# Layer-norm transposes folded into the probability transposes of a decoder block's cross-attention steps

## The chip, the cores and the metric

The kernel is one program on one core of a Trainium2 chip. The metric is device time in microseconds, the median of several runs. One execution was also profiled; its time stands apart from the median, and both are given below.

The core has a matrix engine (TensorE, in the profile PE for matmuls and PEld for weight loads), VectorE (DVE), ScalarE (ACT), GpSimd (POOL), and SyncE (SP), which issues the DMAs here. Each works through its own list of instructions in order. Between engines the order is kept by semaphores: an instruction adds to one when it is done (`then_inc`), and another engine waits until it has reached a value (`wait_ge`).

## What is computed

A pre-norm decoder block over 16 sequences of 128 tokens, width 256, in float32: windowed self-attention with 8 heads, cross-attention with 16 heads of 64, and a feed-forward part with ternary weights and a layer norm in its middle.

```python
x = x + _L0_attn_ref(_layernorm(x, axis=-1), L0_attn_Wqkv, L0_attn_Wout)
x = x + _L0_xattn_ref(_layernorm(x, axis=-1), ctx_1024, ctx_1024, L0_xattn_w_q, L0_xattn_w_k, L0_xattn_w_v, L0_xattn_w_o)
x = x + _L0_ffn_ref(_layernorm(x, axis=-1), L0_ffn_W_fc, L0_ffn_ln_w, L0_ffn_ln_b, L0_ffn_W_proj)
```

## The kernel before

The 16 sequences are worked on in 8 groups of two. A first phase (A) does self-attention for all groups. The second phase, with which the change deals, runs steps i = 0 to 7, each a software pipeline: cross-attention (X) of group i, the projections of group n = i + 1, the first half of the feed-forward part (C) of group m = i - 1 and the second half of group mo = i - 2. A last part, without a successor group, is written out by itself (i = 7). All order is written by hand, per engine: `b_step` exists once for TensorE (L800), once for ScalarE (L1171), once for VectorE (L1526) and once for GpSimd (L1799). Steps 0 to 2 are written out; steps 3 to 6 are a hardware loop on TensorE (L873) and ScalarE, steps 3 to 5 on VectorE and GpSimd.

The cross-attention of a group has four blocks w of four heads in two row sets. On TensorE `b_group(i, w)` (L783) first multiplies the transposed probabilities of the block before by the values (`av`, L428, eight products into `ps_o`, two matmuls each in the trace, L434), then transposes the probabilities of block w (`tr`, L438: 16 tiles of 64 rows, L445, alternately the low rows into `ps_t[0]` and the high rows into `ps_t[1]`). Low and high tiles use different rows of the array and start a few nanoseconds apart; the text calls two such tiles a pair. In groups 1 and 3 the feed-forward part's activations of group mo follow in the same way (`c_tr_64`, L605, into `ps_p`, tile line L610). The waits of all these transposes (`tr_waits`, `c_tr_waits`) are put into `av` as `next_waits`, ahead of its last two products. Afterwards come the scores of another block (`b_s`, L549, line L562), and projections: `b_q`, `b_k`, `b_v` into the two `ps_p` banks, `b_out` and `c_out` into `ps_x`.

The layer-norm transposes (`ln_transposes`, L411) turn the normalised rows `xn` of two sequences in four tiles of 128 x 128 into `ps_x` (line L415). In a step there are two such places: group n of X after the values `b_v` (L813), between groups 0 and 1, and group m of C (L832) ahead of group 2. ScalarE then copies `ps_x` rounded (`x_hi`, L936) and VectorE writes the remainder (`x_lo`, L1288); after that `ps_x` is free for the next writer. On ScalarE the copy of C stands at L1192 of its step, ahead of `o_hi(X, i, 1)` and `pt_copy(X, i, 2)`; on VectorE its remainder stands at L1559, ahead of `o_lo(X, i, 1)`.

A key copy `b_k(n, 3)` on VectorE (L1416, line L1419) empties the second `ps_p` bank ahead of the feed-forward transposes of group 3, and raises `kd_ready`. GpSimd normalises the probabilities (L1704). In step 1, `gamma_total` (L766) follows the X transposes and waits for VectorE's masks (`X.masked`).

Of the kernel before, what the change touches and what calls it, by code (L numbers as in the profile page):

```python
# [24 lines left out]
P = 128  # L25
B, T, D = 16, 128, 256
NB = 2
# [43 lines left out]
class Phase:  # L71


    def __init__(self, sem, norm, tag, units, tiles=0):
        self.norm = norm
        self.U = units
        self.T = tiles

        self.stats_done = sem(tag + "_stats_done")
        self.aggr_done = sem(tag + "_aggr_done")  # L80
        self.vareps_done = sem(tag + "_vareps_done")
        self.rstd_ready = sem(tag + "_rstd_ready")
        self.xn_ready = sem(tag + "_xn_ready")
        self.lnt_done = sem(tag + "_lnt_done")
        self.xh_ready = sem(tag + "_xh_ready")
        self.xl_ready = sem(tag + "_xl_ready")
        self.pj_ready = sem(tag + "_pj_ready")
        self.out_ready = sem(tag + "_out_ready")
        self.resid_done = sem(tag + "_resid_done")
# [91 lines left out]
def decoder_program(nc, x_d, ctxT_d, wqkv_d, wout_d, wx_d, wfcT_d, wprojT_d, lnw_d, lnb_d, const_d, out_d):  # L181
    with ExitStack() as ctx:
# [16 lines left out]
        def sem(name):  # L199
            return ctx.enter_context(nc.semaphore(name))  # L200
# [200 lines left out]
        def _(pe):  # L401
# [9 lines left out]
            def ln_transposes(ph, n):  # L411
                pe.wait_ge(ph.xn_ready, n + 1)
                for b in range(NB):
                    for c in range(DC):
                        last = nc.tensor.transpose(ps_x[:, c * GT + b * T:c * GT + (b + 1) * T],  # L415
                                                   ph.norm.xn[:, b, c * P:(c + 1) * P], ident)
                last.then_inc(ph.lnt_done, 1)


# [5 lines left out]
                pe.wait_ge(ph.normed, i * ph.T + 2 * w + 2)  # L425
                wait_if(pe, ph.pt_ready, 2 * (i * ph.W + w))

            def av(ph, i, w, v, next_waits=None):  # L428
                products = ph.products(w)
                for k, (b, head, buf, h, col) in enumerate(products):  # L430
                    if next_waits is not None and k == len(products) - 2:
                        next_waits()
                    half = slice(HD * (head % 2), HD * (head % 2) + HD)
                    last = mm(ps_o[half, col * P:(col + 1) * P], v[:, b, head * HD:(head + 1) * HD],  # L434
                              probT[:, buf, h * P:(h + 1) * P], start=True, stop=True)
                last.then_inc(ph.av_done, 1)

            def tr(ph, i, w):  # L438

# [340 lines left out]
                    last = mm(ps_x[:, 0:D], bl[:, j, :], wpj[:, j, :], start=False, stop=j == FC - 1)  # L780
                last.then_inc(cb_summed, 1)

            def b_group(i, w, mo=None, freed=None, count=None):  # L783

                pi, pw = (i, w - 1) if w else (i - 1, 3)
                first = isinstance(i, int) and i == 0 and w == 0
                def transposes_wait():
                    tr_waits(X, i, w)
                    if mo is not None:
                        c_tr_waits(mo, w // 2, freed, count)  # L790
                if first:
                    transposes_wait()
                else:
                    av_waits(X, pi, pw)
                    av(X, pi, pw, vB, transposes_wait)
                tr(X, i, w)
                if mo is not None:
                    c_tr_64(mo, w // 2)

            def b_step(i, n, m, mo):  # L800

                start = m is None
                b_group(i, 0)
                b_s(i, 2)
                b_v(i, 1, 0)
                b_v(i, 1, 1)
                if start:
                    pe.wait_ge(A.resid_done, G)
                else:
                    pe.wait_ge(X.resid_done, NB * i - 1)  # L810
                if isinstance(m, int) and m == 1:
                    pe.wait_ge(cb_ready, 1)
                ln_transposes(X, n)  # L813
                if isinstance(m, int) and m == 0:
                    gamma_total()
                if mo is None:
                    b_group(i, 1)
                else:
                    b_group(i, 1, mo, X.v_ready, 4 * i + 4)
                if isinstance(m, int) and m == 0:  # L820
                    pe.wait_ge(thr_step, 1)
                b_s(i, 3)
                if not start:
                    pe.wait_ge(X.xl_ready, n + 1)
                    b_out(i - 1, 1)
                for c in range(2):
                    b_q(n, c, (C.hl_ready, 4 * mo + 1) if mo is not None else None)
                for c in range(2):
                    b_k(n, c)
                if m is not None:  # L830
                    pe.wait_ge(X.resid_done, NB * i)
                    ln_transposes(C, m)  # L832
                b_group(i, 2)
                b_s(n, 0)
                for c in range(2, 4):
                    b_q(n, c)
                for c in range(2, 4):
                    b_k(n, c)
                if mo is None:
                    b_group(i, 3)  # L840
                else:
                    b_group(i, 3, mo, X.kd_ready, 3 * n + 3)
                b_s(n, 1)
                if mo is not None:
                    pe.wait_ge(C.xl_ready, m + 1)
                    c_out(mo, 0, ps_x)
                if m is not None:
                    if isinstance(m, int) and m == 0:
                        pe.wait_ge(tern_ready, 2)
                    if mo is not None:  # L850
                        c_fc(m, 0, C.hl_ready, 4 * mo + 3)
                    else:
                        c_fc(m, 0, X.kd_ready, 3 * n + 2)
                if mo is not None:
                    c_out(mo, 1, ps_x)
                if mo is not None:
                    c_fc(m, 1, C.g_ready, 4 * m + 1)
                    pe.wait_ge(C.resid_done, mo + 1)
                elif m is not None:
                    pe.wait_ge(C.xl_ready, m + 1)  # L860
                else:
                    pe.wait_ge(X.xl_ready, n + 1)
                    pe.wait_ge(w2_ready, WP)
                b_out(i, 0)
                if mo is None and m is not None:
                    c_fc(m, 1, C.g_ready, 4 * m + 1)
                for s in range(2):
                    b_v(n, 0, s, (C.g_ready, 4 * m + 3) if m is not None else None)
# [1 line left out]
            b_step(1, 2, 0, None)  # L870
            bias_row()
            b_step(2, 3, 1, 0)
            with pe.Fori(3, G - 1) as i:  # L873
                b_step(i, i + 1, i - 1, i - 2)
            i, z, m, mo = G - 1, G - 1, G - 2, G - 3

# [49 lines left out]
        def _(act):  # L926
# [244 lines left out]
            def b_step(i, n, m, mo):  # L1171
                o_hi(X, i - 1, 3)
                pt_copy(X, i, 0)
                exp(X, i, 4)
                b_v(i, 1, 0)
                b_v(i, 1, 1)
                if n is not None:
                    x_hi(X, n)
                    ctx_hi(n)
                if mo is not None:  # L1180
                    c_hi_64(mo, 0)
                exp(X, i, 5)
                o_hi(X, i, 0)
                pt_copy(X, i, 1)
                exp(X, i, 6)
                if n is not None:
                    b_q(n, 0)
                    b_q(n, 1)
                exp(X, i, 7)
                if n is not None:  # L1190
                    b_k(n, 0)
                x_hi(C, m)  # L1192
                o_hi(X, i, 1)
                pt_copy(X, i, 2)
                if n is not None:
                    b_q(n, 2)
                    exp(X, n, 0)
                    b_q(n, 3)
                    exp(X, n, 1)
                if mo is not None:  # L1200
                    c_hi_64(mo, 1)
                o_hi(X, i, 2)
                pt_copy(X, i, 3)
                if n is not None:
                    exp(X, n, 2)
                table_for(ACT.Gelu)
                c_gelu(m, 0)
                c_gelu(m, 1)
                table_for(ACT.Exp)
                if n is not None:  # L1210
                    exp(X, n, 3)
                    b_v(n, 0, 0)
                    b_v(n, 0, 1)
# [40 lines left out]
        def _(dve):  # L1254
# [271 lines left out]
            def b_step(i, n, n2, m, mo):  # L1526
# [28 lines left out]
                recip(X, i, 7)  # L1555
                if n is not None:
                    b_k(n, 1)
                if not start:
                    x_lo(C, m)  # L1559
                if mo is None and not start:  # L1560
                    ternarise(0)
                o_lo(X, i, 1)
# [7 lines left out]
                if n is not None:  # L1570
                    recip(X, n, 0)
                    b_k(n, 2)
                    b_k(n, 3)
                    recip(X, n, 1)
                if mo is not None:
                    h_lo_64(mo, 1)
# [335 lines left out]
```

## Time and profile before

| what | value |
|---|---|
| median of 3 runs | 516.52 us (516.02 to 516.86) |
| the profiled execution, its own time | 515.45 us |
| its span in the trace | 513.5 us |
| TensorE matmuls busy | 97% of the span |
| TensorE weight loads busy | 88% |
| ScalarE, VectorE, GpSimd busy | 71%, 68%, 49% |
| granted TensorE clock | full (2.4 GHz) throughout |

The span runs from the first instruction's start to the last one's end; the execution's own time is 1.95 us longer. Matmuls are pipelined: one starts while the last is still counted as busy, and their ends are modelled. A busy share of TensorE near 100% therefore says that it was never without work for long, not that it could not be quicker; the distance from start to start tells more. "Idle before" is the time that an engine did nothing before an instruction, followed by the engine, tile and line whose semaphore ended it. "issue" means that the profile shows nothing that it waited for.

### The profile page before, as it was taken

The numbers are of one execution on the slowest core, as the hardware profiler recorded it, in microseconds if no ns is written. First come the engines' busy times: TensorE is split into PE (matmuls) and PEld (weight loads), VectorE is DVE, ScalarE is ACT, GpSimd is POOL, SyncE is SP. The second block draws the span as 40 slices with busy tenths as digits, with TensorE's granted clock in tenths as the row PEclk, the third lists the DMA queues.
The fourth block names the chain that finished last, engine by engine and source line by source line (L and its number), as shares of the span: only waits on it lengthen the run. The fifth ranks groups of instructions, "written<-read, shape, count | busy, mean of one in ns | idle before, by whom it ended". The sixth has DMA issues, their size and how long they took to land.

```text
span 513.5 us, 15014 instructions
## 1 busy us (share of the span) xinstructions
PE 499.8 (97%) x5318; PEld 450.2 (88%) x5318; DVE 347.4 (68%) x1500; ACT 363.4 (71%) x1149; POOL 251.2 (49%) x249
## 2 busy tenths in 40 slices
PE   8879999999999999999999999999999999999997
PEld 8768988998899898898898899899989989988797
DVE  4988877977754453678785576577658557465686
ACT  4277676767776788977776786787777778676832
POOL 2877778677753332322661463345155236333650
PEclk9999999999999999999999999999999999999999
DMA  8501110111010400000000000000002000000001
GB/s 270 186 2 43 44 43 3 42 43 42 1 65 1 160 27 2 22 2 2 22 2 2 1 22 3 0 20 0 0 0 82 0 21 1 0 21 1 1 2 63
DMA packets 11172, 16.23 MB, mean 32 GB/s; under 512 B 752, under 2 KB 9200, under 8 KB 11120
## 3 DMA queue, kind: packets, MB, share of 16 engines
q1 hardware_dynamic: 11120, 15.54, 8.8%
q8 instruction: 32, 0.52, 0.4%
q14 instruction: 20, 0.16, 0.1%
HBM read 13.44 MB, written 2.10 MB: 30 GB/s over the span
## 4 chain that ended last, share of the span: by engine, by line
PE 79%; DVE 9%; ACT 5%; issue 3%; DMA 1%; POOL 1%; SPq 0%; DVEq 0%; ACTq 0%
PE ps_p L407 13%; PE ps_p L409 11%; PE ps_p L408 11%; PE ps_o L434 8%; PE ps_s L562 6%; PE ps_t L445 5%; PE ps_x L407 3%; PE ps_x L408 3%; PE ps_x L409 3%; ACT prob L946 3%; PE ps_p L581 2%; PE ps_p L582 2%; PE ps_x L617 2%; PE ps_x L618 2%; PE ps_p L504 2%
## 5 line engine op out<-in xcount | busy, mean ns | idle before, releaser
L946 ACT ACTIVATE prob<-prob,mx 128x128 f32<-128x128 f32 x384 | 149.1, 394 | 28.1 <-DVE mx L1300 28.1
L1704 POOL TENSOR_TENSOR prob<-prob,rc 128x512 f32<-128x512 f32 x96 | 102.2, 1072 | 114.4 <-DVE rc L1307 112.4
L946 ACT ACTIVATION_READ_ACCUMULATOR prob<-prob,mx 128x1 f32 x384 | 73.9, 192 | 0.0
L928 ACT ACTIVATE probT<-ps_t 128x512 f32<-128x512 f32 x96 | 52.0, 597 | 18.4 <-PE ps_t L445 17.9
L1300 DVE CUSTOM_DVE_ANT_0 prob<-ps_s,mask_c 128x128 f32<-128x128 f32 x256 | 56.7, 286 | 9.0 <-issue 5.8
L1311 DVE TENSOR_TENSOR ol<-ps_o,oh 128x512 fp32r<-128x512 f32 x48 | 32.8, 682 | 29.4 <-ACT oh L928 29.4
L1711 POOL TENSOR_TENSOR ropec<-ropec,ropes 128x256 f32<-128x256 f32 x64 | 46.6, 754 | 4.4 <-DVE ropes L1328 4.4
L1788 POOL TENSOR_TENSOR grstd<-gvareps,neghalf 128x1 f32<-128x1 f32 x16 | 8.8, 552 | 65.8 <-DVE gvareps L1496 65.8
L1792 POOL TENSOR_TENSOR g<-g,lnw_bc 128x1024 f32<-128x1024 f32 x14 | 33.7, 2404 | 8.1 <-DVE g L1501 8.1
L434 PE MATMUL ps_o<-probT,vB 128*64 128x128 f32 x512 | 36.5, 280 | 1.2 <-ACT probT L928 0.8
L407 PE MATMUL ps_p<-ch,w 128*128 128x256 f32 x128 | 36.5, 285 | 0.5 <-ACT q_t L1064 0.4
L407 PE MATMUL ps_p<-xh,w 128*128 128x256 f32 x128 | 36.6, 286 | 0.0
L407 PE MATMUL ps_x<-w,oh 128*128 128x256 f32 x128 | 36.6, 286 | 0.0
L562 PE MATMUL ps_s<-k_t,q_t 64*128 64x128 f32 x512 | 35.6, 279 | 0.2 <-DVE k_t L1419 0.2
L408 PE MATMUL ps_p<-xl,w 128*128 128x256 f32 x128 | 35.7, 279 | 0.0
L409 PE MATMUL ps_p<-xh,w 128*128 128x256 f32 x128 | 35.6, 278 | 0.0
L408 PE MATMUL ps_x<-w,oh 128*128 128x256 f32 x128 | 35.6, 278 | 0.0
L408 PE MATMUL ps_p<-cl,w 128*128 128x256 f32 x128 | 35.6, 278 | 0.0
L409 PE MATMUL ps_p<-ch,w 128*128 128x256 f32 x128 | 35.6, 278 | 0.0
L409 PE MATMUL ps_x<-w,ol 128*128 128x256 f32 x128 | 35.6, 278 | 0.0
L928 ACT ACTIVATE oh<-ps_o 128x512 fp32r<-128x512 f32 x48 | 28.5, 593 | 9.9 <-PE ps_o L434 8.5
L434 PEld LDWEIGHTS ps_o<-probT,vB 128*64 128x64 f32 x512 | 27.2, 136 | 9.0 <-issue 5.6
(253 smaller groups left out, 1659.4 us busy)
## 6 DMA issues: line engine op xcount, KB each, us to landing
stage<-wx SPq DMA_DIRECT2D x8, 512.0 KB, 3.3
craw<-ctxT SPq DMA_DIRECT2D x8, 256.0 KB, 2.6
out<-x_sb SPq DMA_DIRECT2D x7, 256.0 KB, 2.2
x_sb<-x SPq DMA_DIRECT2D x1, 1536.0 KB, 11.2
w1raw<-wqkv SPq DMA_DIRECT2D x2, 512.0 KB, 7.5
fraw<-wfcT SPq DMA_DIRECT2D x1, 1024.0 KB, 4.9
fraw<-wprojT SPq DMA_DIRECT2D x1, 1024.0 KB, 8.8
x_sb<-x SPq DMA_DIRECT2D x2, 256.0 KB, 4.9
```

Source lines behind the costliest of these rows:

```text
L407: mm(out, lh, rh, start=first, stop=False)
L408: mm(out, lh, rl, start=False, stop=False)
L409: return mm(out, ll, rh, start=False, stop=last)
L434: last = mm(ps_o[half, col * P:(col + 1) * P], v[:, b, head * HD:(head + 1) * HD], probT[:, buf, h * P:(h + 1) * P], start=True, stop=True)
L562: last = mm(ps_s[h][:, s * P:(s + 1) * P], q_t[r, pair, b * T:(b + 1) * T], k_t[r, pair, b * T:(b + 1) * T], start=True, stop=True)
L928: return nc.scalar.activation(out, in_, ACT.Copy)
L946: last = nc.scalar.activation(p, p, ACT.Exp, bias=mx[:, t % 4, h:h + 1], scale=-1.0, accum_out=sm[:, t % 4, h:h + 1])
L1300: last = nc.vector.tensor_tensor_reduce(prob[:, t % 4, h * P:(h + 1) * P], bank[:, h * P:(h + 1) * P], masks[:, h, :], -1.0, 3.0e38, ALU.a ...
L1311: tt(ph.pair_heads(ol, w), ph.pair_bank(ps_o), f32(ph.pair_heads(oh, w)), ALU.subtract).then_inc(ph.ol_ready, 1)
L1704: tt(p, p, bcast(rc[:, t % 4, :], P), ALU.mult).then_inc(ph.normed, 1)
L1711: last = tt(mc[:, ab, :], mc[:, ab, :], ms[:, 1 - ab, :], op)
L1792: tt(g[b][:, :], g[b][:, :], lnw_bc[:, :], ALU.mult).then_inc(C.gn_ready, 1)
```

## The change

It touches the cross steps on three engines.

On TensorE, `tr_with_ln` takes the place of `tr` at group 0 (with the layer norm of X) and at group 2 (with that of C). It issues 12 pairs of 64-row tiles: the layer norm's four low tiles beside the first four high tiles of the probabilities, four pairs of probabilities alone, and the last four low tiles of the probabilities beside the layer norm's four high tiles. All eight layer-norm tiles go to `ps_x`. Ahead of the first high one TensorE waits for a new semaphore, `ln_half`, which its own last low one raises. The separate `ln_transposes` go where this is done: for X in steps 1 and 3 to 6, for C in steps 1 to 6. Steps 0 and 2 keep the X transposes as they were (with an increment of `ln_half`), and so does the written-out end with those of C. The waits for `resid_done` and `xn_ready` stand ahead of `tr_with_ln`.

`av` no longer takes `next_waits`: the waits of `tr` stand behind all products, and those of `c_tr_64` stand behind `tr`. The hardware loop of TensorE becomes a loop in Python, so its four steps are written out. On ScalarE `x_hi(C, m)` moves behind `b_q(n, 3)`, on VectorE `x_lo(C, m)` behind `b_k(n, 3)`.

```diff
-            def av(ph, i, w, v, next_waits=None):
-                products = ph.products(w)
-                for k, (b, head, buf, h, col) in enumerate(products):
-                    if next_waits is not None and k == len(products) - 2:
-                        next_waits()
+            def av(ph, i, w, v):
+                for b, head, buf, h, col in ph.products(w):
...
+            def tr_with_ln(ph, i, w, ln, n):
+
+                def block(r, c):
+                    rows, j, h = slice(HD * r, HD * r + HD), c // TH, c % TH
+                    return nc.tensor.transpose(ps_t[r][:, c * HD:(c + 1) * HD],
+                                               prob[rows, (2 * w + j) % 4, h * P:(h + 1) * P], ident[rows, rows])
+
+                def ln_block(r, k):
+                    rows, b, c = slice(HD * r, HD * r + HD), k // DC, k % DC
+                    at = c * GT + b * T + HD * r
+                    return nc.tensor.transpose(ps_x[:, at:at + HD], ln.norm.xn[rows, b, c * P:(c + 1) * P],
+                                               ident[rows, rows])
+                for k in range(12):
+                    if k < 4:
+                        low = ln_block(0, k)
+                        if k == 3:
+                            low.then_inc(ln.ln_half, 1)
+                    else:
+                        low = block(0, k - 4)
+                        if k == 11:
+                            low.then_inc(ph.transposed, 1)
+                    if k == 8:
+                        pe.wait_ge(ln.ln_half, n + 1)
+                    high = block(1, k) if k < 8 else ln_block(1, k - 8)
+                high.then_inc(ln.lnt_done, 1)
...
-                if first:
-                    transposes_wait()
+                if not first:
+                    av_waits(X, pi, pw)
+                    av(X, pi, pw, vB)
+                tr_waits(X, i, w)
+                if ln is not None:
+                    pe.wait_ge(*ln_freed)
+                    pe.wait_ge(ln.xn_ready, n + 1)
+                    tr_with_ln(X, i, w, ln, n)
                 else:
-                    av_waits(X, pi, pw)
-                    av(X, pi, pw, vB, transposes_wait)
-                tr(X, i, w)
+                    tr(X, i, w)
                 if mo is not None:
+                    c_tr_waits(mo, w // 2, freed, count)
                     c_tr_64(mo, w // 2)
...
-                b_group(i, 0)
+                late_ln = start or isinstance(m, int) and m == 1
+                if late_ln:
+                    b_group(i, 0)
+                else:
+                    b_group(i, 0, ln=X, n=n, ln_freed=(X.resid_done, NB * i - 1))
...
                 if m is not None:
-                    pe.wait_ge(X.resid_done, NB * i)
-                    ln_transposes(C, m)
-                b_group(i, 2)
+                    b_group(i, 2, ln=C, n=m, ln_freed=(X.resid_done, NB * i))
+                else:
+                    b_group(i, 2)
...
-            with pe.Fori(3, G - 1) as i:
+            for i in range(3, G - 1):
                 b_step(i, i + 1, i - 1, i - 2)
...
```

## Rows read from the trace of the kernel before

**Rows 1.** Windows, second loop step: length, engines busy (instructions), clock, DMA share, GB/s.

```profile
332.10:375.40 43.30, 43.30 (x451) 39.17 (x450) 27.92 (x125) 32.49 (x100) 18.39 (x17) 1.00 0.02 6
```

**Rows 2.** Chain that ended last, cross steps: start us, us, engine, tile, line, count.

```profile
210.45 0.81 PE ps_o L434 x12
211.72 0.64 PE ps_t L445 x16
...
222.23 1.02 PE ps_o L434 x16
223.26 0.64 PE ps_t L445 x16
...
272.12 0.81 PE ps_o L434 x12
273.43 0.64 PE ps_t L445 x16
...
315.48 1.22 PE ps_o L434 x16
```

**Rows 3.** Timeline of matmuls around the X transposes: start us, us, instruction, shapes, count.

```profile
337.29 0.40 PE L409 MATMUL ps_p<-w,cl 128*128 128x512 f32 x1
...
338.05 1.09 PE L434 MATMUL ps_o<-probT,vB 128*64 128x128 f32 x16
...
339.62 0.66 PE L610 MATMUL ps_p<-const,g 64*128 64x64 f32 x16
340.12 0.66 PE L562 MATMUL ps_s<-k_t,q_t 64*128 64x128 f32 x8
```

**Rows 4.** Timeline of matmuls where values are followed by products at once.

```profile
331.72 0.39 PE L409 MATMUL ps_p<-w,cl 128*128 128x512 f32 x1
332.04 0.44 PE L434 MATMUL ps_o<-probT,vB 128*64 128x128 f32 x4
```

**Rows 5.** Timeline of matmuls around groups 2 and 3 of the same step.

```profile
349.55 0.28 PE L409 MATMUL ps_p<-ch,w 128*128 128x256 f32 x1
...
350.20 1.09 PE L434 MATMUL ps_o<-probT,vB 128*64 128x128 f32 x16
...
358.51 0.28 PE L409 MATMUL ps_p<-ch,w 128*128 128x256 f32 x1
358.71 1.29 PE L434 MATMUL ps_o<-probT,vB 128*64 128x128 f32 x16
```

**Rows 6.** Timeline of ScalarE behind the feed-forward transposes.

```profile
340.32 0.60 ACT L928 ACTIVATE hTh<-ps_p 128x512 fp32r<-128x512 f32 x1 [0.81 <-PE ps_p L610]
```

**Rows 7.** Timelines of VectorE and of TensorE's weight loads at late waits.

```profile
358.82 0.69 DVE L1419 COPY k_t<-ps_p 128x512 f32<-128x512 f32 x1 [0.92 <-PE ps_p L409]
...
359.57 0.20 PEld L434 LDWEIGHTS ps_o<-probT,vB 128*64 128x64 f32 x4 [0.22 <-DVE k_t L1419]
...
211.28 0.20 PEld L434 LDWEIGHTS ps_o<-probT,vB 128*64 128x64 f32 x4 [0.26 <-POOL prob L1704]
```

**Rows 8.** TensorE's wait instructions by line (PEldq is its sequencer), then the chain.

```profile
L553 PEldq EVENT_SEMAPHORE  x1: 51/51/51, 264.5 to 264.5; - x1
...
L340 PEldq EVENT_SEMAPHORE  x1: 51/51/51, 264.6 to 264.6; - x1
...
264.51 0.64 PE ps_t L445 x16
265.15 0.95 PE ps_s L562 x16
```

**Rows 9.** List of TensorE's waits: who waited for whom, us in total, times, longest.

```profile
PE ps_s L771 <- DVE mx L1300: 0.6, 1, 0.6
```

**Rows 10.** Timeline of matmuls at the first cross group, where no products stand ahead.

```profile
172.35 0.28 PE L409 MATMUL ps_x<-woh,ol 128*128 128x256 f32 x1
172.56 0.71 PE L445 MATMUL ps_t<-const,prob 64*128 64x64 f32 x16
```

**Rows 11.** Timeline of matmuls, the first feed-forward product into `ps_x`.

```profile
362.03 0.38 PE L617 MATMUL ps_x<-wpj,hTh 128*128 128x256 f32 x1
```

More of the change, by code:

```diff
@@ L84, in __init__ @@
         self.lnt_done = sem(tag + "_lnt_done")
+        self.ln_half = sem(tag + "_ln_half")
         self.xh_ready = sem(tag + "_xh_ready")
@@ L416, in ln_transposes @@
                                                    ph.norm.xn[:, b, c * P:(c + 1) * P], ident)
+                        if b == 0 and c == 0:
+                            last.then_inc(ph.ln_half, 1)
                 last.then_inc(ph.lnt_done, 1)
@@ L781, in bias_row, with b_group @@
                 last.then_inc(cb_summed, 1)
-            def b_group(i, w, mo=None, freed=None, count=None):
+            def b_group(i, w, mo=None, freed=None, count=None, ln=None, n=None, ln_freed=None):
                 pi, pw = (i, w - 1) if w else (i - 1, 3)
                 first = isinstance(i, int) and i == 0 and w == 0
[L787 to L790, printed above, removed]
-                if first:
-                    transposes_wait()
-                else:
-                    av_waits(X, pi, pw)
-                    av(X, pi, pw, vB, transposes_wait)
-                tr(X, i, w)
+                if not first:
[6 more added lines that the diff above has]
+                    tr_with_ln(X, i, w, ln, n)
+                else:
+                    tr(X, i, w)
                 if mo is not None:
+                    c_tr_waits(mo, w // 2, freed, count)
                     c_tr_64(mo, w // 2)
@@ L808, in b_step @@
                     pe.wait_ge(A.resid_done, G)
-                else:
+                    ln_transposes(X, n)
+                elif late_ln:
                     pe.wait_ge(X.resid_done, NB * i - 1)
-                if isinstance(m, int) and m == 1:
                     pe.wait_ge(cb_ready, 1)
-                ln_transposes(X, n)
-                if isinstance(m, int) and m == 0:
+                    ln_transposes(X, n)
+                elif mo is None:
                     gamma_total()
@@ L1198, in b_step @@
                     b_q(n, 3)
+                    x_hi(C, m)
                     exp(X, n, 1)
@@ L1557, in b_step @@
                     b_k(n, 1)
-                if not start:
-                    x_lo(C, m)
                 if mo is None and not start:
@@ L1573, in b_step @@
                     b_k(n, 3)
+                if not start:
+                    x_lo(C, m)
+                if n is not None:
                     recip(X, n, 1)
```

1 line of the change is left out of this document (removed).

## The prediction, made before the changed kernel was run

> **What bounds the kernel now.** I read the windows of the repeated cross steps first, then the chain that ended last, then single places of the timeline and the list of waits. The loop's four steps take 43.30 us each, TensorE busy throughout and its granted clock 1.00, that is 2.4 GHz; ScalarE has work for 32.5 us of one, VectorE for 27.9, GpSimd for 18.5 [rows 1]. The reader is to see that a step is as long as TensorE's own stream, and the change is priced in starts on TensorE: the distance from one matmul's start to the next. Busy rows overlap and don't add up. What the other engines do counts only where TensorE waits for it. In the chain, such places show as products L434 (`av`) that last longer than elsewhere [rows 2].
>
> **Part 1: the full-width layer-norm transposes go.** In `b_step` four of them (L415) stand between the last value matmul and the next products. With them, the last matmul at 337.29 is followed by products at 338.05, 0.76 us later [rows 3]; without them it is 0.32 (331.72 to 332.04) [rows 4]. So the fold takes 0.44 us from the path per X place. Before group 2 (ffn layer norm, C) the distance is 0.65 (349.55 to 350.20), against 0.20 without one (358.51 to 358.71) [rows 5]: 0.45. The idle stretch of about 0.2 us before products is there either way, so no second one is saved.
>
> **Part 2: eight 64-row tiles come back as four more pairs.** The tile transposes of the ffn (L610) are of the same shape: 16 of them, 8 pairs, take from 339.62 to 340.12 [rows 3], so 0.0625 us a pair, and four pairs cost 0.25. The probability transposes cost the same once they run. Net per fold without the wait: X 0.19, C 0.20.
>
> **Part 3: the wait for `ln_half`.** In `tr_with_ln` the low halves of the layer norm are pairs 0 to 3 and the high halves pairs 8 to 11; before the high one of pair 8 TensorE waits for its own low tile of pair 3. Behind this instruction stand all further work of TensorE: four high tiles, three low ones, then the scores. ScalarE waits for `transposed` and `lnt_done` behind it. Before has no wait of TensorE for itself, so I bound it. A 64-row group ends as 339.62 + 0.66 = 340.28 [rows 3], and ScalarE starts on its result at 340.32 [rows 6], 0.04 later; after VectorE's copy ends (358.82 + 0.69 = 359.51) TensorE resumes at 359.57, 0.06 later [rows 7]. A group's last tile starts about 0.22 before that end (0.66 less seven pairs at 0.0625), so the semaphore of pair 3 should be seen some 0.22 + 0.06 = 0.28 us after its start. Pair 8 is due 5 x 0.0625 = 0.31 after it, its weight load 0.06 sooner, at 0.25. So the load comes about 0.03 late: 0.03 us per fold. Lower bound nothing; a gain has no cause, as nothing is freed. Upper bound: a change of tile shape, where the next start comes 0.20 after the last [rows 5] instead of 0.06, and the first pair after it takes some 0.05 more: 0.19. I take 0.03, as the rows of the semaphores are nearest to it.
>
> *What this leaves behind.* While the sequencer stands at the wait, it can't work ahead. The scores that follow an X fold (`b_s(i, 2)`) have one wait, carried by the first load: nothing more. Those behind a C fold (`b_s(n, 0)`) have four, in a step written out two semaphore instructions and the load: these start at 264.5 and 264.6, 0.1 apart, just as the transposes begin at 264.51, and are hidden under them until the scores at 265.15 [rows 8]. After the change they come behind the release, about 0.50 us into the group (0.22 until pair 3, 0.28 to see it); with the dispatch of the last tiles (0.1), two instructions (0.2) and 0.06 the load is at 0.86, while twelve pairs are done with their starts at about 0.74. So 0.11 us per C fold, bounds nothing and 0.22.
>
> The Trainium skill, "TensorE: Matmul & The Clock Gate", table at its head and Part 1, gives TensorE a queue of 64 instructions that reorders weight loads in part. By that rule what lies behind the wait would already be queued, and the second cost would vanish: the sum would be larger by 6 x 0.11 = 0.66. The trace doesn't show where a wait is held, so this is a rival below.
>
> *Folds.* X folds at i = 1, 3, 4, 5, 6 (0 and 2 stay plain), C folds at i = 1 to 6. At i = 1 TensorE waits after its X transposes for VectorE's masks anyway (`gamma_total` L771, 0.6 us) [rows 9], so that X fold gains nothing. X: 4 x (0.19 - 0.03) = 0.64. C: 6 x (0.20 - 0.03 - 0.11) = 0.36.
>
> **Part 4: the waits leave the products.** Before, the waits of both kinds of transposes stand ahead of the last two products of `av`, and a late one stops them. An undisturbed group needs 1.03 us to its transposes (222.23 to 223.26); at 272.12 it needs 1.31, at 210.45 1.27 (a second such group at 251.20), and 315.48 stands for four with 1.22 instead of 1.02 [rows 2]. The releaser of the four is the key copy `b_k(n, 3)` [rows 7], which only the ffn transposes need; after the change it is waited for behind `tr`, at least 0.7 us later, and is long there. At 251.20 and 272.12 it is again the ffn's bank that is late. At 210.45 the late one is the normalised probabilities [rows 7]: there the wait moves behind the products and disappears in the 0.2 us idle stretch that follows them. Gain 0.28 + 2 x 0.24 + 4 x 0.20 = 1.56. Next late would be nothing I can see: the probabilities are a quarter step ahead.
>
> The cover for the moved waits is the sequencer's work ahead during the 16 products. In the very first cross group the waits already stand directly before `tr`: from 172.35 to 172.56, 0.21, as at every change of shape [rows 10]. So nothing; without the cover two semaphore instructions, 0.2 us, in each of 31 groups.
>
> **Part 5, at nothing.** The loop written out removes register steps that no row shows TensorE waiting for: its four steps are equal [rows 1]. `x_hi(C)` and `x_lo(C)` move behind group 2's work. `x_lo` (0.69) then follows the key copy that ends at 359.51 [rows 7], so `ps_x` is free at about 360.2, against `c_out` at 362.03 [rows 11]: cover 1.8 us, and without it TensorE stalls by what is missing. `recip(X, n, 1)` and its normalisation come 0.7 us later, for transposes of the next step. On ScalarE `x_hi` delays `exp(X, n, 1)` by 0.6 and gives the same back to `o_hi` and `pt_copy` ahead of it. No DMA moves on SyncE's queue; GpSimd's order is untouched.
>
> **Sum.** 0.64 + 0.36 + 1.56 = 2.56 us off the profiled execution's 515.45 us (span 513.5 and 1.95 around it): 512.9. The median of the runs shown is 1.07 above that execution; taken from it, 516.52 - 2.56 = 513.96, so I say 513.9. About 0.2% (1.0 us) is what a measurement of this kernel can tell from no change.
>
> **Rivals.**
> *Nothing is held behind the wait* (the wait is over in time, the loads behind it are queued): 4 x 0.19 + 6 x 0.20 + 1.56 = 3.52, 513.0. For it: 0.03 us is within the error of my estimate. Against: in-order work, and the four late waits inside `av`, where the loads behind them stood too [rows 7]. Chance 0.22.
> *The self-wait is dear*: 0.19 for the wait and 0.11 for the scores eat the folds, 4 x 0 + 6 x (-0.10) = -0.60, and 1.56 of Part 4 stays: 0.96, 515.6. For it: no row shows such a wait; the modelled ends of matmuls may be too early. Against: ScalarE starts 0.04 after one [rows 6]. Chance 0.14.
> *Slower: the transposes' waits are no longer covered.* Place: between `av` and `tr` in 31 groups; price 0.2 us each, 6.2 in all, against a gain of 2.56: 3.6 us slower, 520.2. It decides from 0.08 us a group on. For it: each fold puts two more waits at that place, so the queue of waits is longer than in any row of before. Against: 172.35 to 172.56 [rows 10]. Chance 0.08.
> *Another engine takes the time back*: the folds and Part 4 shorten TensorE but a step stays paced by the ScalarE/VectorE ring, so about 0.5 us is left: 516.0. Against: 10.8 us of ScalarE's step are free [rows 1]. Chance 0.06.
>
> **How the numbers follow.** The forecast has 0.50, the rivals 0.22, 0.14, 0.08 and 0.06. The time is the forecast's, 513.9. The range leaves out the slower rival and the one on pace: from 512.6 (the full gain, 513.0, and 0.4 for the spread of the runs) to 515.8 (the dear wait). Faster by over 0.2% (below 515.5): 0.50 + 0.22 + a third of the dear wait, 0.77. Within 0.2%: 0.14. Slower by over 0.2%: 0.09, the slower rival and the tail of the last.
>
> **What would show it.** Right: products of group 3 at 1.02 us everywhere; the distance to products 0.32 and 0.20 at all places; a folded group some 0.8 us long, with a gap of at most 0.05 before its ninth pair; scores after a C fold about 0.1 late, after an X fold not. Wrong: a gap of 0.2 before the ninth pair (dear wait); more than 0.21 between products and transposes (lost cover); TensorE idle before `c_out` or the values (other engines' pace); steps that differ among i = 3 to 6 (the loop).

## The result, and the profile after

The median is 513.20 us (512.77 to 513.62, 4 runs) against 516.45 us (4 runs) for the kernel before on the same chip. The ratio on record is 0.9951 with a 95% interval of [0.9933, 0.9969], which is 1.6 to 3.5 us less (the two medians alone divide to 0.9937). Forecast were 513.9 us and a range of 512.6 to 515.8. The profiled execution took 512.77 us with a span of 510.7; before it was 515.45 and 513.5.

The windows of two repeated steps, in the columns of [rows 1]:

```profile
330.70:373.53 42.83, 42.76 (x458) 38.73 (x457) 27.84 (x125) 32.42 (x100) 18.46 (x17) 1.00 0.03 8
373.53:416.36 42.83, 42.76 (x457) 38.72 (x456) 27.84 (x125) 32.43 (x100) 18.45 (x17) 1.00 0.10 32
```

A step is 42.83 us long, where it was 43.30. ScalarE, VectorE and GpSimd do the same work as before.

The chain that ended last, at the places that answer to [rows 2]:

```profile
271.53 1.02 PE ps_o L434 x16
272.56 0.64 PE ps_t L471 x16
...
314.37 1.02 PE ps_o L434 x16
315.40 0.64 PE ps_t L471 x16
```

The products of groups 1 and 3 now last 1.02 us in all cross steps; none holds a wait. The timeline of matmuls around a folded X group, against [rows 3]:

```profile
330.37 0.40 PE L410 MATMUL ps_p<-w,cl 128*128 128x512 f32 x1
330.70 1.09 PE L434 MATMUL ps_o<-probT,vB 128*64 128x128 f32 x16
331.72 0.27 PE L448 MATMUL ps_x<-const,xn 64*128 64x64 f32 x1
...
331.96 0.47 PE L442 MATMUL ps_t<-const,prob 64*128 64x64 f32 x9
332.27 0.24 PE L448 MATMUL ps_x<-const,xn 64*128 64x64 f32 x1
...
332.52 1.12 PE L588 MATMUL ps_s<-k_t,q_t 64*128 64x128 f32 x16
333.57 0.50 PE L408 MATMUL ps_p<-w,ch 128*128 128x512 f32 x1
```

Values to products are 0.33 us apart (0.76 in [rows 3]). The folded group lasts 332.52 - 331.72 = 0.80, 0.25 more than a plain one. Its fourth pair starts at 331.96, the ninth at 332.27: 0.31 for five pairs, so TensorE's wait for itself leaves no gap ahead of the ninth pair; the high tiles behind it follow 0.02 late. The scores take 1.05 (1.04 behind a plain group).

The same around a folded C group, against [rows 5]:

```profile
348.04 0.28 PE L410 MATMUL ps_p<-ch,w 128*128 128x256 f32 x1
348.25 1.09 PE L434 MATMUL ps_o<-probT,vB 128*64 128x128 f32 x16
349.27 0.27 PE L448 MATMUL ps_x<-const,fn 64*128 64x64 f32 x1
...
349.51 0.52 PE L442 MATMUL ps_t<-const,prob 64*128 64x64 f32 x10
349.83 0.23 PE L448 MATMUL ps_x<-const,fn 64*128 64x64 f32 x1
...
350.06 0.46 PE L588 MATMUL ps_s<-k_t,q_t 64*128 64x128 f32 x4
```

And the two semaphore instructions of the scores behind this group, by their lines, as in [rows 8]:

```profile
L579 PEldq EVENT_SEMAPHORE  x1: 51/51/51, 349.8 to 349.8; - x1
...
L341 PEldq EVENT_SEMAPHORE  x1: 51/51/51, 349.9 to 349.9; - x1
```

They start at the release of the wait, with the last four pairs still to come, and are over before the scores are due. Of the 0.11 us that I had charged at most 0.02 is there: the group lasts 0.79, and its scores take 1.06 instead of 1.04.

One place lost what another gained. At i = 1 the matmuls behind the scores of group 1:

```profile
212.63 0.38 PE L588 MATMUL ps_s<-k_t,q_t 64*128 64x128 f32 x3
213.18 0.39 PE L408 MATMUL ps_x<-w,oh 128*128 128x256 f32 x1 [0.17 <-DVE xl L1321]
```

The output projection waits for VectorE's `x_lo`, so that the scores' segment is 1.28 us instead of 1.04: the 0.24 us won in the products before it are given back.

### The profile page after: what moved, and what is told of

Same layout as the page of the kernel before. It is cut to its first block, busy times and chain, and to the rows that moved or that the text cites. A ratio compares the mean times of both kernels' runs of the same rounds, so it can differ in the third digit from the quotient of the medians.

```text
span 510.7 us, 15009 instructions
## 1 busy us (share of the span) xinstructions
PE 496.9 (97%) x5362; PEld 448.1 (88%) x5362; DVE 347.0 (68%) x1500; ACT 362.6 (71%) x1149; POOL 251.3 (49%) x249
## 4 chain that ended last, share of the span: by engine, by line
PE 80%; DVE 10%; ACT 4%; issue 3%; DMA 1%; POOL 1%; SPq 0%; DVEq 0%; ACTq 0%
PE ps_p L408 13%; PE ps_p L410 12%; PE ps_p L409 12%; PE ps_o L434 8%; PE ps_s L588 6%; PE ps_t L471 4%; PE ps_x L408 3%; PE ps_x L409 3%; PE ps_x L410 3%; ACT prob L977 2%; PE ps_p L607 2%; PE ps_p L608 2%; PE ps_x L643 2%; PE ps_x L644 2%; PE ps_p L530 2%
## 5 line engine op out<-in xcount | busy, mean ns | idle before, releaser
L434 PE MATMUL ps_o<-probT,vB 128*64 128x128 f32 x512 | 35.0, 279 | 1.0 <-ACT probT L959 0.8
```

## The experiments

Executions differ by up to 2 us ahead of the cross steps (in the profiled ones the products of group 0 at i = 1 start between 202.32 and 204.52 us), and the medians with them. The granted clock has a share in it: in five of the thirteen profiled executions it was 1.00 from 36 to 40 us, and their cross steps start at 202.32 to 203.41; in the other eight it was 0.57 to 0.74 there, and they start at 203.81 to 204.52 (last section). So beside the median I give the **six steps**: from the start of the products of group 0 at i = 1 to that at i = 7 in the profiled execution, 258.51 us for the kernel before (203.41 to 461.92). Where a segment of a step is given ("the last keys take 3.07"), it is the distance from its first matmul's start to the first start of the segment behind it. The ratio is to the kernel before on the same chips (516.34 to 516.73 us).

| kernel | median us | ratio [interval] | six steps us |
|---|---|---|---|
| the change (profile above) | 513.20 | 0.9951 [0.9933, 0.9969] | 255.84 |
| the change again | 513.53 | 0.9949 [0.9936, 0.9962] | 255.71 |
| moved waits alone | 515.15 | 0.9975 [0.9964, 0.9986] | 257.63 |
| folds alone | 516.11 | 0.9988 [0.9977, 1.0000] | 258.59 |
| wait one pair behind | 515.30 | 0.9982 [0.9969, 0.9995] | 257.73 |
| loop written out alone | 516.70 | 1.0012 [1.0000, 1.0024] | 259.55 |
| copies back | 515.61 | 0.9985 [0.9969, 1.0001] | 259.07 |
| X folds only | 513.70 | 0.9957 [0.9943, 0.9971] | 256.90 |
| query copy first | 511.35 | 0.9902 [0.9887, 0.9918] | 253.62 |
| late waits on the load | 512.48 | 0.9919 [0.9902, 0.9936] | 255.12 |
| both of these | 511.55 | 0.9902 [0.9887, 0.9918] | 253.39 |
| loop written out, late waits on the load | 515.92 | 0.9986 [0.9972, 0.9999] | 258.41 |

**The change again**, to have it beside the others on the same chips.

> The changed kernel itself, beside the kernel before and the experiments on the same chip. By the prediction's sum 2.56 us less than before; by the two traces' spans (513.5 and 510.7) 2.8 us less. A result within 2.3 to 3.2 us less fits both; under 2.0 would say that the chip of the first measurement flattered it.

It takes 2.86 us less than the kernel before by the medians, within what was expected, and its steps are those of the first profile (42.82 and 42.83 from i = 3 on).

**The moved waits alone.** The kernel before with its loop written out and the waits as in the change; no folds.

```diff
-                if first:
-                    transposes_wait()
-                else:
-                    av_waits(X, pi, pw)
-                    av(X, pi, pw, vB, transposes_wait)
+                if not first:
+                    av_waits(X, pi, pw)
+                    av(X, pi, pw, vB)
+                tr_waits(X, i, w)
                 tr(X, i, w)
                 if mo is not None:
+                    c_tr_waits(mo, w // 2, freed, count)
                     c_tr_64(mo, w // 2)
```

> Part 4 alone: the waits of the transposes stand behind the products, those of the ffn's transposes behind the probabilities' transposes, all layer-norm transposes stay 128 x 128, and the loop is written out. Theory A (the late waits inside the products were worth what the products' length showed, 0.28 + 2 x 0.24 + 4 x 0.20 = 1.56 us, all of it gained): 1.56 us less than before. Theory B (the stall comes back at the next wait: at step 1 the first output projection then waits for VectorE's x_lo, as the changed kernel's trace shows with a distance of 442 ns in place of 202): 1.3 us less. Rival (ScalarE paces the step, another wait takes it all back): less than 0.5.

The products are at 1.02 us, but a repeated step is 43.17, only 0.13 shorter than 43.30. At the query copy (below) and at the GELU TensorE now waits longer: the last half of the keys takes 3.15 instead of 3.07, the second output of the feed-forward 1.96 instead of 1.83 to 1.87. What theory B named is there (at i = 1 the scores' segment is 1.28 us instead of 1.04), and by the median, 1.24 us less, it was right; but the six steps gain only 0.88, less than either theory. The next run shows what took the rest.

**The loop written out alone.**

```diff
-            with pe.Fori(3, G - 1) as i:
+            for i in range(3, G - 1):
```

> The kernel before with nothing but TensorE's hardware loop written out (its steps 3 to 6). Theory A (Part 5 of the prediction: nothing waits for the loop's register steps or for the fetch of more code): the same time as before within 0.5 us, steps of 43.3 us. Rival (the register steps ahead of the scores of the next group are paid for, 0.1 us a step): 0.4 us less, steps of 43.2.

The time can hardly be told from before, but neither expectation had the steps: the four average 43.54 us instead of 43.30, and have become like the step i = 2 that was written out all along (43.61 before). The last keys take 3.18 instead of 3.07, the products of group 3 1.32 instead of 1.22. The timeline shows the place, the query copy and the weight load that waits for it, first in a repeated step of the kernel before:

```profile
356.52 0.58 ACT L1064 ACTIVATE q_t<-ps_p 128x512 f32<-128x512 f32 x1
...
357.15 0.19 PEld L407 LDWEIGHTS ps_p<-ch,w 128*128 128x128 f32 x1 [0.18 <-ACT q_t L1064]
```

then in the same step with the loop written out:

```profile
357.31 0.58 ACT L1064 ACTIVATE q_t<-ps_p 128x512 f32<-128x512 f32 x1
...
358.00 0.19 PEld L407 LDWEIGHTS ps_p<-ch,w 128*128 128x128 f32 x1 [0.24 <-issue]
```

And there, on TensorE's sequencer, the wait instruction ahead of that load, by its line (nothing stands on that line at this place in the loop):

```profile
L340 PEldq EVENT_SEMAPHORE  x1: 51/51/51, 357.9 to 357.9; - x1
```

In the loop the load starts 0.05 us after the copy's end (357.10); written out 0.11 after (357.89), with no releaser of its own: `b_k` waits for the context first and the query copy second. Written out, the first of two waits is carried by the load and the other is a semaphore instruction ahead of it; the late one is then the instruction, and the load comes behind that. Of the 0.11 us that the keys lose, 0.06 is this; the rest is the wider of two spacings at which the matmuls behind it run (last section). The next two runs change nothing but the order.

**The loop written out, late waits on the load.** `b_k` and `c_fc` name the late wait (query copy, GELU) first, `transposes_wait` the bank that the key copy frees.

```diff
-                pe.wait_ge(X.cl_ready, n + 1)
-                b_pairs(n, c, 2, ch, cl, X.q_ready, 4, c + 1, None)
+                wait_if(pe, X.q_ready, n * 4 + c + 1)
+                b_pairs(n, c, 2, ch, cl, X.cl_ready, 1, 1, None)
...
                 def transposes_wait():
+                    if mo is not None:
+                        pe.wait_ge(freed, count)
                     tr_waits(X, i, w)
                     if mo is not None:
-                        c_tr_waits(mo, w // 2, freed, count)
+                        pe.wait_ge(C.gn_ready, NB * mo + w // 2 + 1)
```

> The kernel before with TensorE's loop written out and nothing folded or moved, its late waits (query copy, key copy ahead of the last two products, GELU) given in the order that puts them on the weight load. Theory A: this is what the written-out loop alone had lost, so steps of 43.5 come back to about 43.3, the products of group 3 from 1.32 to 1.22 and the last half of the keys from 3.18 to 3.07; the two steps that were written out before gain too: about 515.4 to 516.0, against 516.70 without the order. Theory B, the written-out loop loses by something else (its longer program): steps stay at 43.5, the time at 516.7.

Theory A. The steps are 43.32, 43.31, 43.25, 43.34, which are before's (43.31, 43.32, 43.23, 43.33). The keys take 3.07 and the products of group 3 1.22 again, and the load follows the copy as in the loop (355.90 + 0.58 = 356.48):

```profile
355.90 0.58 ACT L1067 ACTIVATE q_t<-ps_p 128x512 f32<-128x512 f32 x1
...
356.53 0.19 PEld L407 LDWEIGHTS ps_p<-ch,w 128*128 128x128 f32 x1 [0.18 <-ACT q_t L1067]
```

So writing the loop out costs nothing by itself in these steps; the order of two waits did. At 515.92 against 516.70 the times point the same way. Which wait the load carries is read from the semaphore instruction above and from what the order does.

**Late waits on the load, in the change.** The same order in `b_k` and `c_fc` of the changed kernel.

> The change, with the two waits of the key projection (`b_k`) and of the feed-forward's first product (`c_fc`) given in the other order, so that the one that comes late (the query copy, the GELU) is carried by the weight load and the early one by the semaphore instruction ahead of it. Theory A: a late wait is dearer by about 0.06 to 0.1 us when it stands in a semaphore instruction ahead of the load. The last half of the keys then falls from 3.18 to about 3.08 us and the second output of the feed-forward from 1.97 to about 1.88 (the distances to the next start from 0.35 and 0.26 us to about 0.26 and 0.17); a step from 42.83 to 42.63 or so, six of them 1.2 us, 0.6 where half is waited for elsewhere: 512.3 to 512.9. Theory B, the place of the wait is nothing: 42.83 a step and 513.5.

512.48 us, 0.72 less in the six steps. The last keys fall from 3.18 to 3.12 (theory A had 3.08), the second output from 1.97 to 1.89, but the first output rises from 1.94 to 1.99. So the waits give back some 0.1 us a step; the two steps of 42.61 have 0.1 more, from projections that run at another spacing (last section).

**The folds alone.** The change with the waits of both transposes back ahead of the last two products.

```diff
-                if not first:
-                    av_waits(X, pi, pw)
-                    av(X, pi, pw, vB)
-                tr_waits(X, i, w)
+                if first:
+                    transposes_wait()
+                else:
+                    av_waits(X, pi, pw)
+                    av(X, pi, pw, vB, transposes_wait)
```

> The folds with all waits of tr and of the ffn's transposes back ahead of the last two products of av; only the layer norm's own two waits stand between products and transposes. Products of group 3 should last 1.22 us again in steps 3 to 6. Theory A (forecast: X 0.16, C 0.06 each): 1.0 us less than before. Theory B (nothing is held behind the wait: X 0.16, C 0.18, as the changed trace's segments show): 4 x 0.16 + 6 x 0.18 = 1.7 us less. Rival (the folds are worth nothing and the waits are everything): 0.

Both theories had it faster than it is; the rival's nothing is nearest (0.28 us less by the medians, six steps of 258.59 against 258.51), but not because the folds are worth nothing. Against the loop written out alone the folds save 0.96 us in the six steps; on top of the moved waits they save 1.79 (257.63 to 255.84). The timeline of group 1 shows the rest:

```profile
338.48 0.40 PE L410 MATMUL ps_p<-w,cl 128*128 128x512 f32 x1
338.81 0.88 PE L437 MATMUL ps_o<-probT,vB 128*64 128x128 f32 x12
339.84 0.44 PE L437 MATMUL ps_o<-probT,vB 128*64 128x128 f32 x4 [0.15 <-ACT vB L966]
340.21 0.71 PE L474 MATMUL ps_t<-const,prob 64*128 64x64 f32 x16
```

TensorE, earlier by the X fold, now meets ScalarE's copy of the values inside `av`: the products take 1.40 us (338.81 to 340.21) where in the repeated steps they had never been late. A fold and the wait behind it belong together.

**The wait one pair behind.** The layer norm's high tiles at pairs 4 to 7 instead of 8 to 11.

```diff
-                    if k == 8:
+                    if k == 4:
                         pe.wait_ge(ln.ln_half, n + 1)
-                    high = block(1, k) if k < 8 else ln_block(1, k - 8)
+                    high = ln_block(1, k - 4) if 4 <= k < 8 else block(1, k if k < 4 else k - 4)
```

> The changed kernel with the high layer-norm tiles at pairs 4 to 7, so that the wait for ln_half stands one pair behind the tile that raises it and no longer five. Theory A (the semaphore is seen 0.28 us after the start of the raising tile; the load of the waiting tile is due 0.01 after it): a gap of 0.2 to 0.3 us ahead of the fifth pair's high tile in each of the 11 folds, 10 of them on the path, so 2 to 3 us slower than the changed kernel, about as long as the kernel before. Rival (TensorE keeps its own order and such a wait costs nothing wherever it stands): the same time as the changed kernel, no gap.

Theory A. In the timeline the low half's last tile starts at 333.77, the first high one at 334.06:

```profile
333.77 0.22 PE L448 MATMUL ps_x<-const,xn 64*128 64x64 f32 x1
333.78 0.28 PE L442 MATMUL ps_t<-const,prob 64*128 64x64 f32 x2
334.06 0.27 PE L448 MATMUL ps_x<-const,xn 64*128 64x64 f32 x1
```

TensorE sees its own semaphore 0.29 us after the start of the tile that raises it. At one pair behind that is a gap of 0.2 (0.16 ahead of the tile, 0.05 on the next pair), and a folded group lasts 1.00 to 1.01; the kernel loses 1.8 us by its median (1.89 in the six steps) against the change. At five pairs it costs 0.01 to 0.02.

**The copies back.** The change with `x_hi(C)` ahead of `o_hi(X, i, 1)` and `x_lo(C)` ahead of `o_lo(X, i, 1)`, as before.

```diff
+                x_hi(C, m)
                 o_hi(X, i, 1)
...
                     b_q(n, 3)
-                    x_hi(C, m)
...
                     b_k(n, 1)
+                if not start:
+                    x_lo(C, m)
...
-                if not start:
-                    x_lo(C, m)
```

> The changed kernel with ScalarE's copy x_hi(C) and VectorE's x_lo(C) at their old places, ahead of o_hi(X, i, 1) and o_lo(X, i, 1). Theory A (Part 5: the moves cost nothing and are worth little; ScalarE is held until the folded group is done, some 0.7 us, and has that much idle time before b_q(n, 2)): within 0.5 us of the changed kernel. Rival (the masks of the next group come 1.1 us later on VectorE, the exponentials follow, and the key projection's stall grows): 1 to 3 us slower than the changed kernel.

2.1 us slower than the change by the median, and 3.2 in the six steps of the profiled execution, where a fall of the clock is added: theory A missed, its rival had it; but the repeated steps are at 42.83 all the same. All is lost at i = 1, where the feed-forward's weights are still made ternary on VectorE. The timeline there:

```profile
223.92 0.69 DVE L1321 TENSOR_TENSOR fl<-ps_x,fh 128x512 fp32r<-128x512 f32 x1 [1.88 <-ACT fh L959]
...
228.08 0.40 ACT L977 ACTIVATE prob<-prob,mx 128x128 f32<-128x128 f32 x1 [1.69 <-DVE mx L1331]
...
228.20 0.28 PE L410 MATMUL ps_p<-ch,w 128*128 128x256 f32 x1
...
230.36 0.36 PE L408 MATMUL ps_p<-ch,w 128*128 128x256 f32 x1 [1.88 <-ACT q_t L1095]
```

`x_lo` must wait for the folded transposes and ScalarE's copy, VectorE idles 1.88 us in front of it, and the ternary weights, the masks, the exponentials and the query copy follow late, until TensorE stands still. The clock then adds to it (last section). It takes the fold to lose this: with the copies at the same old places and no fold (the moved waits alone) step i = 1 is 41.81 us, here 44.83.

**X folds only.** The C transposes stand alone again ahead of group 2.

```diff
-                    b_group(i, 2, ln=C, n=m, ln_freed=(X.resid_done, NB * i))
+                    pe.wait_ge(X.resid_done, NB * i)
+                    ln_transposes(C, m)
+                b_group(i, 2)
```

> The changed kernel with the ffn layer norm (C) transposed in four 128 x 128 tiles ahead of group 2 again; the X folds and the moved waits stay. Theory A (the trace of the changed kernel: distance to products 0.44 less, group 0.24 and scores 0.02 longer, so 0.18 us per C fold): 6 x 0.18 = 1.1 us slower than the changed kernel, steps of 43.01. Theory B (the forecast's 0.06 per C fold): 0.4 us slower. Rival (what a C fold saves is waited for at the key projection behind ScalarE's query copy): no difference.

By the median nothing is lost (513.70 to 513.53), as the rival had it. The steps say otherwise, as theory A had them: 43.01 instead of 42.83, 1.06 us in the six. Its profiled execution began the cross steps 1.04 us earlier than that of the change (202.32 to 203.36), which hides it there. In the medians the clock hides it: five of its ten executions had a mean granted clock of 1.00 and took 513.16 us on average, the five with 0.997 took 514.39; those of the change took 512.77 (one) and 513.43 (five, of both its runs). The timeline around the transposes, 0.53 us (347.64 to 348.17) beside the products:

```profile
347.51 0.28 PE L410 MATMUL ps_p<-ch,w 128*128 128x256 f32 x1
347.64 0.60 PE L416 MATMUL ps_x<-const,fn 128*128 128x128 f32 x4
348.17 1.09 PE L434 MATMUL ps_o<-probT,vB 128*64 128x128 f32 x16
```

Last keys to products are 0.66 us here and 0.21 in the change; 0.45 less the 0.24 and 0.02 that come behind them agrees with the 0.18 us of a step. By its median alone this run is inconclusive.

**Query copy first.** The keys still wait for ScalarE in the change. Here `b_q(n, 3)` and `x_hi(C)` come ahead of both exponentials on ScalarE, and `b_k(n, 2)` ahead of a reciprocal on VectorE.

```diff
                     b_q(n, 2)
-                    exp(X, n, 0)
-                    b_q(n, 3)
                     x_hi(C, m)
+                    b_q(n, 3)
+                    exp(X, n, 0)
                     exp(X, n, 1)
...
-                    recip(X, n, 0)
                     b_k(n, 2)
+                    recip(X, n, 0)
```

> The changed kernel with ScalarE's order b_q(n, 2), x_hi(C), b_q(n, 3), exp(n, 0), exp(n, 1), and on VectorE recip(n, 0) behind b_k(n, 2). Theory A (in the changed kernel the key projections of pairs 2 and 3 last 3.18 us, 0.34 more than the query projections of as many matmuls, because the second waits for ScalarE's b_q(n, 3), which stands behind the four exponentials): 0.3 us less in each of six steps, 1.8 us less than the changed kernel. Rival (ScalarE's later exponentials put off the GELU that the second ffn product waits for, and the time comes back there): less than 0.5 us gained.

511.35 us: faster than both kernels, 2.2 us below the change. ScalarE's timeline in a repeated step:

```profile
352.48 0.60 ACT L1095 ACTIVATE q_t<-ps_p 128x512 f32<-128x512 f32 x1 [1.45 <-PE ps_p L410]
352.97 0.59 ACT L959 ACTIVATE fh<-ps_x 128x512 fp32r<-128x512 f32 x1
353.84 0.60 ACT L1095 ACTIVATE q_t<-ps_p 128x512 f32<-128x512 f32 x1 [0.27 <-PE ps_p L410]
```

The second copy waits only for its projection. The last keys take 2.81 us instead of 3.18, and the step is 42.47: all of the 0.37 reaches the end.

**Both of these**, this order on ScalarE and VectorE and that of the waits.

> The version with ScalarE's query copy ahead of the exponentials, with the waits in that other order too. There the keys no longer wait, only the second output of the feed-forward does (1.96 us). Theory A: that one falls by 0.06 to 0.1, a step from 42.47 to about 42.38, and the time from 511.35 to about 510.8. Theory B: 42.47 and 511.35.

The second output falls from 1.96 to 1.87, the step from 42.47 to 42.35 to 42.51, 0.23 us in six. 511.55 against 511.35 us doesn't tell it: too small for these medians.

## Why the prediction was right in its size, and where its steps failed

The time lay 0.7 us under the forecast and inside the range; the medians differ by 3.25 us, the six steps by 2.67, so some 0.6 comes from outside the steps or from the spread of the executions. The sum, 2.56 us, is met by the six steps (258.51 - 255.84 = 2.67), but not by its terms. Taken in turn, each on top of the one before:

| term | forecast us | measured us in the six steps |
|---|---|---|
| loop written out (Part 5) | 0 | -1.04 |
| moved waits (Part 4) | 1.56 | 1.92 |
| X folds (Parts 1 to 3) | 0.64 | 0.73 |
| C folds (Parts 1 to 3) | 0.36 | 1.06 |

The columns are 259.55 - 258.51, 259.55 - 257.63, 257.63 - 256.90 (this one with the copies moved) and 256.90 - 255.84. Two errors offset each other, which was luck: waits and loop together gave 0.88 instead of 1.56, the folds 1.79 instead of 1.00. Nor does the sum's agreement to 0.1 us mean much: the last output projection of a step, which neither a fold nor a moved wait touches, takes 2.73 instead of 2.83 us in three of the four repeated steps (last section).

- **Part 1** held: 0.43 and 0.44 us removed per fold, by values to products 0.33 and keys to products 0.21.
- **Part 2** held: a folded group is 0.25 (X) and 0.24 (C) longer.
- **Part 3, the self-wait**, held: forecast 0.28 us until the semaphore is seen and 0.03 of a gap; 0.29 in the run with the wait one pair behind, and high tiles 0.01 to 0.02 late in the change. The dear self-wait (0.19) is out.
- **Part 3, "So 0.11 us per C fold"**, failed. I let the two semaphore instructions start after the dispatch of the last tiles, for which I put 0.1 us from no row; they start at the release (349.8), beside them. Measured is 0.02 per fold, so that a C fold is worth 0.18, not 0.06. Here the first rival was right: nothing that costs time is held. The Trainium skill ("TensorE: Matmul & The Clock Gate", table at its head and Part 1) gives TensorE a queue of 64 instructions that lets weight loads go ahead of running matmuls. By that rule, as I read it, the second cost would vanish. In the time the trace agrees (0.02 us), though its rows show another reason: the two instructions were not done ahead of the wait, they only fit behind it.
- **X folds** held at 0.16 a step in the repeated steps (3.40 to 2.97 before the products, less 0.25 and 0.02). At i = 1 the wait for the masks took the gain, as forecast; the other 0.15 there is a shorter wait for the query copy (last keys 3.30 to 3.15).
- **Part 4**: the products are at 1.02 us to the transposes everywhere, like an undisturbed group before, so the moved waits found their cover. "Next late would be nothing I can see" failed at i = 1: `x_lo` took 0.24 back. In the written-out steps the waits were worth 0.29, not 0.20, since the late one was dearer there.
- **Part 5, "At nothing"** failed for the loop. That no row shows TensorE waiting for the register steps was true and beside the point: what changed with the loop is which of two waits the weight load carries. [rows 7] show the load at 0.06 after the copy, in the loop. About 0.1 us at each of two or three late waits a step; the run with the order alone changed gets it back. The change with TensorE's hardware loop kept wasn't tried.
- **Part 5, the copies**: moving them cost nothing, as forecast. It wasn't seen that the fold needs the move: without it the kernel loses 2.1 us by the median, and in the trace all of it at i = 1.
- **Additive terms** were taken for granted. The folds gain 1.79 us where the waits have left the products and 0.96 where not.
- Of the rivals, uncovered waits didn't come (1.02 us to the transposes, not 1.2). Another engine did take some time back, but by where its copy stands in ScalarE's order, not by its load.

## What to carry to other kernels

Before a loop of a program is written out, or waits are regrouped, look at each place with two waits on one instruction: the one that comes late should be carried by the instruction itself (0.05 us here, against 0.11 behind a semaphore instruction). When an engine that bounds the kernel is made faster, look at which copy it will then meet, and move that copy up in its engine's order: here that gave another 2.2 us without touching TensorE. Compare the stretch that was changed, not only whole times, where the rest of the program varies by more than the edit is worth.

## What the runs showed of the hardware

**A stall can cost twice.** In the run with the copies back, TensorE stood still until 230.36. The windows there, in the columns of [rows 1]:

```profile
228.00:230.40 2.40, 0.52 (x6) 0.35 (x4) 2.37 (x13) 2.32 (x10) 0.00 (x0) 1.00 0.00 0
231.30:234.90 3.60, 3.60 (x38) 3.05 (x39) 2.00 (x9) 1.05 (x4) 2.69 (x3) 0.54 0.00 0
235.00:238.00 3.00, 3.00 (x29) 2.52 (x26) 1.86 (x19) 1.98 (x7) 0.00 (x0) 1.00 0.03 8
```

The granted clock was 0.54 over the second window, so it was at the lower of its two levels (1.2 GHz) for most of it, and products and transposes took 1.91 and 0.91 us instead of 1.03 and 0.55: 1.2 us on top of the 2.0 of the stall. The same is seen early in the run of the change beside the experiments:

```profile
32.00:36.00 4.00, 1.99 (x44) 1.72 (x48) 1.94 (x5) 3.96 (x15) 4.00 (x6) 1.00 0.00 0
36.00:40.00 4.00, 4.00 (x69) 3.60 (x64) 2.87 (x24) 1.51 (x4) 3.85 (x4) 0.57 0.01 4
```

and not in the kernel before, whose TensorE idles there just as long at a stretch (2.03 us up to 35.99, against 2.01 up to 35.30):

```profile
32.00:36.00 4.00, 1.49 (x23) 1.03 (x22) 2.59 (x10) 3.95 (x15) 4.00 (x7) 1.00 0.00 0
36.00:40.00 4.00, 4.00 (x99) 3.64 (x100) 3.02 (x25) 2.42 (x10) 3.88 (x4) 1.00 0.02 4
```

The run with the copies back shows both by itself: it idled for 2.00 us up to 35.44 and kept a granted clock of 1.00 from 36 to 40, and its 1.88 us up to 230.36 were followed by the 0.54. So the length of the idle stretch alone doesn't decide; what does stays open. Such falls are much of what spreads the times: of the kernel before's 73 executions beside the experiments, the 15 with a mean granted clock of 1.00 took 514.83 to 515.82 us, the 44 with 0.997 took 515.74 to 517.47 and the 8 with 0.993 took 516.95 to 517.90.

**Two spacings.** The same 128x256 matmuls start 113 ns apart in some segments and 118 in others: the last keys of the change run at 118 behind their wait (355.99 to 356.93 for eight), those of the kernel before at 113 behind theirs. A projection of 24 takes 2.73 or 2.83 us by that. It accounts for differences of 0.1 us between equal segments in this document; its cause was not found.
